# Turning two blocks of routed rows in one tile slot, a zero fill placed after two swaps, and a first norm in uneven groups

## The chip, the cores and the metric

The kernel runs on one core of one Trainium2 chip. The metric is the device time of one execution in microseconds (us), the median of three runs. The engines are TensorE (PE, with its weight loads shown apart as PEld), VectorE (DVE), ScalarE (ACT), GpSimd (POOL) and SyncE (SP), which here only issues DMAs. Each engine works through its own instructions in order and waits on semaphores for the others.

## The reference, cut to what matters

The input is 4 sequences of 256 tokens with 256 features: 1024 rows, which the kernel handles as 8 tiles of 128 rows.

```
x  = L0_attn_hidden_states                       # (4, 256, 256)
xn = layernorm(x)
s  = latent_attention(xn)                        # 16 heads, RoPE on 64 of 192 columns, causal softmax
g  = silu(gated_attention(xn))                   # 16 heads of 16 columns, shared key and value per token
x  = x + s * g
xn = layernorm(x)
s  = log_space_recurrence(xn)                    # k = xn @ W_z, h~ = xn @ W_h, cumulative sum over features,
                                                 # cumlogsumexp over time, normed over everything, layernorm
g  = silu(moe(xn))                               # router picks 1 of 8 experts; routed + shared expert
x  = x + s * g
```

In the mixture of experts each token's row is scaled by sigmoid(top logit) and goes through one expert (256 -> 2 x 512, silu(g) * u, -> 256); every row also goes through the shared expert.

## The kernel before

Every engine has one hand-written stream; what stands in one `@block` is executed by that engine in exactly that order.

**Start.** SP loads `x` in four pieces of two tiles (semaphores `s_x0` to `s_x3`), then the weights. DVE takes a piece at a time: `variance(k)` (bn_stats for two tiles, bn_aggr for two, one tensor_scalar into `ve`), then `normed_rows(k - 1)` for the piece before. POOL raises `ve` to the power -1/2 in between (`rows_root`, line 884, semaphore `s_rstd`). PE turns each tile's normed rows (`rows_turned`, line 1284) and, from the third tile on, multiplies them with `w_in` (`inputs`, line 1297).

**Latent attention.** For every pair of heads `n` the rotary part of the queries is copied to `raw` (ACT line 1070), and SP's `swap(n, h)` (line 395) copies 4 x 32 partitions of it to `rot` with neighbours exchanged, h = 0 and 1 for the two halves of the tokens. POOL multiplies `raw` by the cosine (`cosine`, line 907), DVE `rot` by the sine (`sine`, line 561), and DVE adds both (`rotated_a`, `rotated_b`, lines 569 and 572). Units of scores are worked off beside this: PE scores, DVE maximum (line 247), ACT exp (line 280), DVE reciprocal (line 262), POOL scaling (line 270), PE turn (line 236). Between the swaps of pair 0 and of pair 1 SP clears the DRAM buffer `sorted_rows`: one small DMA for the last column (line 408) and one of 1920 KB for the rest (line 410), whose source `no_keys` POOL has zeroed by a memset (line 924, semaphore `s_kz`).

**Routing.** After the second norm DVE works out for each token which expert it takes and at which row it stands in `sorted_rows` (`pos_i`, line 718, semaphore `s_pos`). Around it stands `k_rows(h)` (lines 681 and 682), which moves the recurrence's k out of PSUM: `k_rows(0)` before the router's work, `k_rows(1)` (n = 4 and 5) between the gate and the ranks. POOL scales the rows (`gated(t)`, lines 970 and 971) and writes them one tile at a time with an indirect DMA (line 983; `s_scat0` counts tiles 0 to 3, `s_scat1` tiles 4 to 7). The scaled rows of tiles 0 to 3 lie at the end of `y`, those of tiles 4 to 7 in four buffers of `MB`. Tiles 6 and 7 are scaled only after the first indirect DMA, since their buffers overlap weights that PE still reads.

**Experts.** PE then goes through M = 23 slots `m`: the shared expert on tiles 0 to 4 (m = 0 to 4), then 15 blocks of 128 sorted rows (A0 = 5, m = 5 to 19), then the shared expert on tiles 5 to 7. In slot m PE does `gate_up(m)` (line 1625), `turn_inner(m - 1)` (line 1284), `rows_in(k)` for the block of slot m + 2 (also line 1284: two transposes of the block's rows `xb[k % 2]`), `down(m - 2)` (line 1643) and a `piece(m)` of the recurrence; the first of these pieces is a cumulative sum over the features (line 1662) in slot 4. So `rows_in(0)` stands in slot 3 and `rows_in(1)` in slot 4. ACT does Silu (line 1256), copies turned block rows out of PSUM (`rows_in`, line 1210) and does its piece; in slot 3 its `rows_in(0)` comes last, after the piece (a natural logarithm, line 1226). DVE does `inner_rows` (line 732), in slots 1 to 4 `inner_turned` (line 738), `row_numbers` (line 758), `out_rows` (line 753) and its piece (line 792 in slot 3). The turned rows of all blocks use PSUM bank 7, as the cumulative sums do; `bank7` makes PE wait until ACT has emptied it. SP loads blocks 0 and 1 (line 447) once all eight indirect DMAs have landed, and block k from 2 on once block k - 2 has been turned and its row numbers have been read.

## Time and profile before

| | us |
|---|---|
| median of 3 runs | 462.59 (461.51 to 463.27) |
| the profiled execution, its time | 463.57 |
| the profiled execution, its span | 460.9 |
| PE busy | 438.6 (95% of the span) |
| DVE busy | 312.4 (68%) |
| ACT busy | 265.2 (58%) |
| POOL busy | 196.3 (43%) |

The span runs from the first to the last instruction; 2.67 us of the profiled execution's time lie around it. Times in the rows further down are counted from the span's start. Busy shares are means over stages with different limits, so a change is read in the stretch in which it acts.

### The profile page before, as it was taken

Reading aid. Unit: us, or ns where it says so; the run is one execution under the profiler, and the core shown is the slowest. Engines: PE = TensorE matmul, PEld = TensorE weight load, DVE = VectorE, ACT = ScalarE, POOL = GpSimd, SP = SyncE. Lnnn points to the kernel's source line nnn. Section 1 sums busy time; section 2 is a strip of 40 time slices with the busy share of each in tenths; the row PEclk is TensorE's granted clock in tenths of the full one; section 3 lists DMA queues with packets and bytes.
Section 4 is the critical chain, followed back from the end, with each engine's and each line's share of the span. In section 5 each row is a group of like instructions: output and inputs, shape, how many; then the busy total and the mean of one; then the engine's idle time right before and its main releaser. Section 6 shows DMA issues by size and latency. Waiting matters only on the chain.

```text
span 460.9 us, 8155 instructions
## 1 busy us (share of the span) xinstructions
PE 438.6 (95%) x2408; PEld 297.3 (64%) x2408; DVE 312.4 (68%) x1050; ACT 265.2 (58%) x677; POOL 196.3 (43%) x275
## 2 busy tenths in 40 slices
PE   3999998999999999999999999999799999999995
PEld 2775555666766766777777778754465666666654
DVE  5099688677678678889889885865464267323767
ACT  2453616667767766778787863268942267336113
POOL 2059338768877758651111000137601473232220
PEclk9999999999999999999999999999899999999999
DMA  8891270658658110010000004899400011110023
GB/s 273 209 281 44 48 204 12 91 89 99 91 81 105 46 27 22 2 47 1 4 1 1 2 2 165 276 393 395 142 22 24 26 45 46 47 46 24 23 82 125
DMA packets 35786, 42.17 MB, mean 91 GB/s; under 512 B 10176, under 2 KB 29760, under 8 KB 35232
## 3 DMA queue, kind: packets, MB, share of 16 engines
q1 hardware_dynamic: 34496, 38.58, 32.3%
q0 software_dynamic: 1104, 3.02, 1.8%
q8 instruction: 20, 0.33, 0.3%
q14 instruction: 22, 0.18, 0.1%
q10 hardware_dynamic: 144, 0.07, 0.1%
HBM read 27.22 MB, written 6.04 MB: 72 GB/s over the span
## 4 chain that ended last, share of the span: by engine, by line
PE 72%; DVE 10%; DMA 5%; ACT 4%; issue 4%; POOL 3%; SPq 2%; DVEq 0%; ACTq 0%; POOLq 0%
PE ps L1625 14%; PE ps L1643 7%; PE ps L236 7%; PE ps L1517 6%; PE ps L229 6%; PE ps L1284 5%; PE ps L228 5%; PE ps L1407 4%; PE ps L1356 3%; PE ps L1320 3%; DMA R<-R 2%; PE ps L1297 2%; PE ps L1454 2%; POOL sorted_rows L983 2%; ACT MB L280 2%
## 5 line engine op out<-in xcount | busy, mean ns | idle before, releaser
L270 POOL TENSOR_SCALAR MB<-MB,ri 128x128 f32<-128x128 f32 (+1 forms) x128 | 69.3, 553 | 34.2 <-DVE ri L262 33.7
L280 ACT ACTIVATE MB<-MB,mx 128x128 f32<-128x128 f32 (+1 forms) x128 | 57.1, 447 | 46.2 <-DVE mx L247 46.0
L280 ACT ACTIVATE R<-R,mx 128x128 f32<-128x128 f32 (+1 forms) x128 | 50.6, 447 | 12.2 <-DVE mx L247 11.9
L247 DVE CUSTOM_DVE_ANT_0 MB<-ps,tables 128x128 f32<-128x128 f32 (+1 forms) x128 | 40.3, 352 | 23.8 <-PE ps L229 23.6
L1625 PE MATMUL ps<-EXP,rope_feat 128*128 x120 | 54.1, 594 | 0.0
L732 DVE TENSOR_TENSOR MB<-MB,ps 128x512 f32<-128x512 f32 x23 | 15.8, 686 | 49.4 <-ACT MB L1256 28.1
L1256 ACT ACTIVATE MB<-ps 128x512 f32<-128x512 f32 x23 | 13.7, 597 | 60.7 <-PE ps L1625 60.6
L247 DVE CUSTOM_DVE_ANT_0 R<-ps,tables 128x128 f32<-128x128 f32 (+1 forms) x128 | 40.3, 354 | 7.8 <-PE ps L229 7.5
L256 DVE COPY EXP<-ps 128x384 f32<-128x384 f32 x80 | 43.7, 548 | 1.8 <-PE ps L236 1.8
L1625 PEld LDWEIGHTS ps<-EXP,rope_feat 128*128 128x128 f32 x120 | 22.5, 190 | 23.8 <-issue 23.4
L1021 POOL DMA_INDIRECT token_rows<-MB,row_i x15 | 16.6, 1106 | 49.8 <-DVE MB L753 49.3
L1356 PE MATMUL ps<-EXP,y 128*128 128x512 f32 x64 | 33.3, 602 | 3.9 <-ACT xnT L1078 2.6
L1517 PE MATMUL ps<-SH,EXP 128*128 128x256 f32 x128 | 34.1, 382 | 0.0
L236 PE MATMUL ps<-ident,MB 128*128 128x128 f32 x192 | 31.6, 273 | 1.6 <-POOL MB L270 1.6
L236 PE MATMUL ps<-ident,R 128*128 128x128 f32 x192 | 31.3, 273 | 0.3 <-DVE EXP L256 0.3
L884 POOL TENSOR_TENSOR rstd<-ve,half_neg 128x2 f32<-128x2 f32 x12 | 8.8, 729 | 51.9 <-DVE ve L482 51.9
L936 POOL CAST QS<-EXP 128x256 fp32r (+1 forms) x32 | 11.9, 400 | 44.3 <-PE ps L229 44.3
L907 POOL TENSOR_TENSOR R<-R,rope_feat 128x512 f32<-128x512 f32 x16 | 24.8, 1549 | 12.7 <-DMA R<-R 12.7
L236 PEld LDWEIGHTS ps<-ident,MB 128*128 128x128 f32 x192 | 24.7, 141 | 8.4 <-POOL MB L270 2.6
L1625 PE MATMUL ps<-SH,xnT 128*128 128x512 f32 x64 | 29.2, 603 | 0.0
L1643 PE MATMUL ps<-EXP,MB 128*128 x120 | 28.5, 380 | 0.7 <-DVE MB L753 0.7
L1357 PE MATMUL ps<-q_tail,w_tail 128*128 128x512 f32 x32 | 25.4, 794 | 0.0
(256 smaller groups left out, 1021.3 us busy)
## 6 DMA issues: line engine op xcount, KB each, us to landing
EXP<-in_w_gu SPq DMA_DIRECT2D x8, 1024.0 KB, 13.0
R<-R SPq DMA_DIRECT2D x64, 64.0 KB, 2.0
EXP<-in_w_dn SPq DMA_DIRECT2D x8, 512.0 KB, 12.3
EXP<-in_w_nope SPq DMA_DIRECT2D x1, 2048.0 KB, 10.9
EXP<-in_w_o SPq DMA_DIRECT2D x1, 2048.0 KB, 13.1
EXP<-xn SPq DMA_DIRECT2D x16, 128.0 KB, 4.6
EXP<-EXP SPq DMA_DIRECT2D x16, 128.0 KB, 4.8
MB<-sorted_rows SPq DMA_DIRECT2D x15, 128.5 KB, 2.0
```

The costliest lines, as they stand in the source:

```text
L229: nc.tensor.matmul(bank[:, P:WIDE], c.q_of(odd, j, 2 * b + 1), c.k_of(j, b, S), start=True, stop=True)\
L236: last = nc.tensor.transpose(ps[:, TB[l % 2], k * P:(k + 1) * P], c.prob[l % c.prob_depth][:, k * P:(k + 1) * P], ident[:, :])
L247: last = nc.vector.tensor_tensor_reduce(out=c.scr[l % c.scr_depth][:, lo:hi], in0=ps[:, c.banks[u % c.depth], lo:hi], in1=mask[:, lo:hi], ...
L256: nc.vector.tensor_copy(c.turned(l), ps[:, TB[l % 2], 0:WIDE]).then_inc(c.s_pt, 1)
L270: last = nc.gpsimd.tensor_scalar(v[:, lo:hi], v[:, lo:hi], ri[:, at, k + q:k + q + 1], 1.0, ALU.mult, ALU.mult)
L280: last = nc.scalar.activation(c.prob[l % c.prob_depth][:, lo:hi], c.scr[l % c.scr_depth][:, lo:hi], ACT.Exp, bias=c.least(l, q), scale=-1. ...
L907: tt(v, v, rope_feat[:, 0, :].unsqueeze(1).broadcast_to([P, 2, S]), ALU.mult).then_inc(sem("s_cosine"), 1)
L1356: mm_(ps[:, QB[h], :], wcat0[:, n, at:at + P], qaT0[:, h * 512:(h + 1) * 512], start=True, stop=False)
L1357: mm_(ps[:, QB[h], :], tail[:, at:at + P], q_tail[:, 0, h * 512:(h + 1) * 512], start=False, stop=False)
L1517: ins = mm_(ps[:, bank, q * D:(q + 1) * D], xcT[:, n, t:t + P], wo_abs[:, n, :], start=(n == 0), stop=(n == NP - 1))
L1625: last = mm_(ps[:, bank, :], rows(k), weight(m, k * 2 * FF + w * FF, FF), start=(k == 0), stop=(k == 1))
L1643: last = mm_(ps[:, down_bank(m), 0:D], innT_sb[m % 2][:, k * P:(k + 1) * P], weight(m, DK * 2 * FF + k * D, D), start=(k == 0), stop=(k == 3))
```

## The change

Three edits in one.

The first norm: the pieces of `x` are no longer (2, 2, 2, 2) tiles but (1, 2, 2, 3). DVE's order changes with it: in each group the norm of the group before now stands between bn_stats and bn_aggr; before it stood behind the tensor_scalar of the same group.

The zero fill: SP issues the 1920 KB fill of `sorted_rows` behind both swaps of pair 1, not ahead of them, and POOL's memset that it waits for stands ahead of the two cosines of pair 0, not behind them.

The routed rows: the scaled rows of tiles 0 to 5 lie in `y`, those of tiles 6 and 7 in `ob[0]` and `ob[1]`, which overlap nothing that is still in use, so POOL scales all eight tiles ahead of the first indirect DMA. `out_rows` of tile 1 waits for the first four indirect DMAs and that of tile 5 for the last four (before, tile 3 waited for the first four). DVE does `k_rows` for n = 5 behind `pos_i` and no longer ahead of it. Block 0 is turned in slot 4, together with block 1, and into the bank of inner rows that is free there (bank 4); only block 1 takes bank 7. ACT and DVE follow: both blocks' copies and row numbers stand in slot 4.

```diff
-        gated_rows = [yflat[:, NT * D - (4 - t) * RW:NT * D - (3 - t) * RW] for t in range(4)] + ob
+        gated_rows = [yflat[:, NT * D - (6 - t) * RW:NT * D - (5 - t) * RW] for t in range(6)] + ob[0:2]
...
-        blocks_in = lambda m: (m + 2 - A0,) if A0 - 2 <= m < A0 + NBLK - 2 else ()
+        blocks_in = lambda m: (0, 1) if m == A0 - 1 else (m + 2 - A0,) if A0 <= m < A0 + NBLK - 2 else ()
+        rows_bank = lambda k: B7 if k else BT[(A0 - 1) % 2]
+        FIRST = ((0, 1), (1, 3), (3, 5), (5, 8))
...
-            eng.wait_ge(sem("s_kz"), 1)
-            eng.dma_start(free_rows[:, :, 0:D], zeros.unsqueeze(1).broadcast_to([P, NBLK, D]))\
-               .then_inc(sem("s_cleared"), 16)
             for n in range(1, NP):
                 swap(n, 0)
                 swap(n, 1)
+                if n == 1:
+                    eng.wait_ge(sem("s_kz"), 1)
+                    eng.dma_start(free_rows[:, :, 0:D], zeros.unsqueeze(1).broadcast_to([P, NBLK, D]))\
+                       .then_inc(sem("s_cleared"), 16)
...
+            for k, (lo, hi) in enumerate(FIRST):
                 dve.wait_ge(sem(f"s_x{k}"), 16)
-                variance(k, x_res)
+                for t in range(lo, hi):
+                    last = nc.vector.bn_stats(st[:, t, :], x_res[:, t, :])
+                link(last)
                 if k >= 1:
-                    normed_rows(k - 1, k, "s_xn0")
-            normed_rows(3, 4, "s_xn0")
+                    first_normed(k - 1)
+                for t in range(lo, hi):
+                    last = nc.vector.bn_aggr(mv[:, t, :], st[:, t, :])
+                link(last)
+                tsc(ve[:, lo:hi], mv[:, lo:hi, 1], 1e-5, None, ALU.add).then_inc(sem("s_var"), 1)
+            first_normed(3)
...
-            k_rows(0)
+            k_rows(0, 1)
...
-            k_rows(1)
+            k_rows(4)
...
             nc.vector.tensor_copy(pos_i[:, :], small[:, 26, :]).then_inc(sem("s_pos"), 1)
+            k_rows(5)
...
-                    if m == 3:
-                        dve.wait_ge(sem("s_scat0"), 64)
+                    if tile_of(m) in (1, 5):
+                        dve.wait_ge(sem(f"s_scat{tile_of(m) // 4}"), 64)
...
-            for t in range(NT - 2):
+            for t in range(NT):
                 gated(t)
             pool.wait_ge(sem("s_pos"), 1)
             for t in range(NT):
-                if t == 1:
-                    pool.wait_ge(sem("s_khp"), 8)
-                    gated(NT - 2)
-                    gated(NT - 1)
                 pool.wait_ge(sem("s_xg"), t + 1)
...
-                if m > A0 - 2:
-                    for k in blocks_in(m):
-                        rows_in(k)
+                for k in blocks_in(m):
+                    rows_in(k)
...
-                if m == A0 - 2:
-                    rows_in(0)
...
                 pe.wait_ge(sem(f"s_xb{k % 2}"), 16 * (k // 2 + 1))
-                bank7("s_xbT_sb", k + 1)
-                tr(ps[:, B7, 0:P], xb[k % 2][:, 0:P])
-                tr(ps[:, B7, P:2 * P], xb[k % 2][:, P:2 * P]).then_inc(sem("s_xbT"), 1)
+                if k == 0:
+                    pe.wait_ge(sem("s_hT_sb"), A0 - 2)
+                else:
+                    bank7("s_xbT_sb", k + 1)
+                tr(ps[:, rows_bank(k), 0:P], xb[k % 2][:, 0:P])
+                tr(ps[:, rows_bank(k), P:2 * P], xb[k % 2][:, P:2 * P]).then_inc(sem("s_xbT"), 1)
```

TensorE around slots 3 and 4, before. L1625 is gate_up, L1284 on MB the turning of inner rows (4 transposes) and of block rows (2 for each block), L1643 down, L1662 the first cumulative sum; the row of L1625 at the top is slot 3's.

```order
L1625 MATMUL ps<-SH,xnT 128x512 x4
L1284 MATMUL ps<-ident,MB 128x128 x6
L1643 MATMUL ps<-SH,MB 128x256 x4
L1625 MATMUL ps<-SH,xnT 128x512 x4
L1284 MATMUL ps<-ident,MB 128x128 x6
L1643 MATMUL ps<-SH,MB 128x256 x4
L1662 MATMUL ps<-R,upper 128x512
```

The same place of TensorE in the changed kernel, where the lines are 1635 (gate_up), 1294 (transposes), 1653 (down) and 1675 (cumulative sum).

```order
L1635 MATMUL ps<-SH,xnT 128x512 x4
L1294 MATMUL ps<-ident,MB 128x128 x4
L1653 MATMUL ps<-SH,MB 128x256 x4
L1635 MATMUL ps<-SH,xnT 128x512 x4
L1294 MATMUL ps<-ident,MB 128x128 x8
L1653 MATMUL ps<-SH,MB 128x256 x4
L1675 MATMUL ps<-R,upper 128x512
```

The two transposes of block 0 have moved one slot later, past slot 3's down and slot 4's gate_up.

GpSimd around the first indirect DMAs, before; COPY and TENSOR_SCALAR together are one `gated(t)`, and the first four rows here are tiles 4 and 5.

```order
L970 COPY MB<-tokens 128x1
L971 TENSOR_SCALAR MB<-xn,small 128x256
L970 COPY MB<-tokens 128x1
L971 TENSOR_SCALAR MB<-xn,small 128x256
L983 DMA sorted_rows<-y,pos_i 1920x257
L970 COPY MB<-tokens 128x1
L971 TENSOR_SCALAR MB<-xn,small 128x256
L970 COPY MB<-tokens 128x1
L971 TENSOR_SCALAR MB<-xn,small 128x256
L983 DMA sorted_rows<-y,pos_i 1920x257 x3
L983 DMA sorted_rows<-MB,pos_i 1920x257 x4
```

The same place of GpSimd in the changed kernel, where `gated` is lines 987 and 988 and the indirect DMA is line 996.

```order
L987 COPY y<-tokens 128x1
L988 TENSOR_SCALAR y<-xn,small 128x256
L987 COPY MB<-tokens 128x1
L988 TENSOR_SCALAR MB<-xn,small 128x256
L987 COPY MB<-tokens 128x1
L988 TENSOR_SCALAR MB<-xn,small 128x256
L996 DMA sorted_rows<-y,pos_i 1920x257 x6
L996 DMA sorted_rows<-MB,pos_i 1920x257 x2
```

The scaling of tiles 6 and 7 has moved ahead of the first indirect DMA, and nothing stands between the eight of them.

## Rows read from the trace of the kernel before

**Rows 1.** The page: busy us of each engine (share of the span) and instructions.

```profile
PE 438.6 (95%) x2408; PEld 297.3 (64%) x2408; DVE 312.4 (68%) x1050; ACT 265.2 (58%) x677; POOL 196.3 (43%) x275
```

**Rows 2.** Waits of PE, whole span: waited for, us in total, times, longest.

```profile
PE ps L1284 <- DVE xn L488: 7.8, 2, 7.2
...
PE ps L1284 <- DMA MB<-sorted_rows: 2.3, 1, 2.3
...
PE ps L1643 <- DVE MB L753: 0.7, 1, 0.7
```

**Rows 3.** The chain that ended last, slots 3 to 5: start us, us, what.

```profile
323.84 4.33 DMA sorted_rows<-MB,pos_i
328.22 2.07 DMA MB<-sorted_rows
...
330.77 2.84 PE ps L1643 x8
333.61 4.01 PE ps L1625 x8
...
338.28 1.73 PE ps L1643 x8
340.01 0.86 PE ps L1662 x2
340.87 3.43 PE ps L1625 x8
```

**Rows 4.** Busy us by stretch (from:to, length, PE to POOL, granted clock, DMA).

```profile
71.65:73.58 1.93, 0.01 (x2) 0.03 (x1) 1.88 (x7) 1.88 (x7) 1.93 (x4) 1.00 0.00 0
...
331.25:334.85 3.60, 3.60 (x8) 2.36 (x7) 1.77 (x4) 3.57 (x4) 0.00 (x0) 0.53 0.12 37
```

**Rows 5.** Timeline of ACT, slots 3 to 5: start, us, line, operation.

```profile
331.69 1.28 ACT L1226 ACT_TABLE_LOAD   x1
332.98 1.92 ACT L1226 ACTIVATE R<-R 128x2056 f32<-128x2056 f32 x1
...
344.33 0.60 ACT L1256 ACTIVATE MB<-ps 128x512 f32<-128x512 f32 x1 [2.77 <-PE ps L1625]
344.83 0.38 ACT L1210 ACTIVATE rope_feat<-ps 128x256 f32<-128x256 f32 x1
```

**Rows 6.** Timeline of DVE, routing and slots 2 and 3.

```profile
307.93 0.74 DVE L681 TENSOR_SCALAR R<-ps,bz 128x512 f32<-128x512 f32 x1
...
309.25 0.38 DVE L705 TENSOR_SCALAR small<-iota 128x8 f32<-128x8 f32 x1
...
327.82 0.42 DVE L753 COPY y<-ps 128x256 f32<-128x256 f32 x1
...
334.93 2.30 DVE L792 TENSOR_TENSOR R<-R 128x2056 f32<-128x2056 f32 x1 [0.86 <-ACT R L1226]
```

**Rows 7.** Timeline of POOL, last scaling, first and second indirect DMA.

```profile
309.68 0.48 POOL L971 TENSOR_SCALAR MB<-xn,small 128x256 f32<-128x256 f32 x1
312.38 1.22 POOL L983 DMA_INDIRECT sorted_rows<-y,pos_i  x1 [2.22 <-DVE pos_i L718]
...
315.00 1.06 POOL L983 DMA_INDIRECT sorted_rows<-y,pos_i  x1 [0.17 <-POOL MB L971]
```

**Rows 8.** Timeline at the start: first bn_stats, PE's third tile.

```profile
4.35 0.75 DVE L477 BATCH_NORM_STATS2 st<-x_res 128x6 f32<-128x256 f32 x2 [3.38 <-DMA x_res<-in_x]
...
8.88 0.69 PE L1284 MATMUL ps<-ident,xn 128*128 128x128 f32 x2 [0.60 <-DVE xn L488]
```

**Rows 9.** DMA issues: count, KB each, median us to landing.

```profile
sorted_rows<-EXP SPq DMA_DIRECT2D x1, 1920.0 KB, 8.9
...
ident<-in_c_ident ACTq DMA_DIRECT2D x1, 64.0 KB, 3.0
```

**Rows 10.** Timeline of DVE in the first units of scores.

```profile
69.81 0.95 DVE L561 TENSOR_TENSOR R<-R,rope_feat 128x512 f32<-128x512 f32 x1 [0.52 <-DMA R<-R]
...
74.41 1.40 DVE L569 TENSOR_TENSOR xnT<-R 64x1024 f32<-64x1024 f32 x1 [0.87 <-POOL R L907]
```

More of the change, by code:

```diff
@@ L359, in _ @@
             load = lambda s, dst, src: eng.dma_start(dst, src).then_inc(sem(s), 16)
[L360 to L361 removed]
+            for h, (lo, hi) in enumerate(FIRST):
+                load(f"s_x{h}", x_res[:, lo:hi, :], x_v[:, lo:hi, :])
             kview = lambda w: w.rearrange("(k p) c -> p k c", p=P)
```

23 lines of the change are left out of this document (13 added, 10 removed).

## The prediction, made before the changed kernel had run

> **What bounds the kernel now.** I read the busy times first [rows 1]: PE works 438.6 of 460.9 us, so outside its few gaps nothing but less PE work makes the kernel faster. Then the list of PE's waits [rows 2]: 7.8 us for the first normed rows (7.2 until the first tile, 0.6 before the third) and one of 2.3 us for the load of the first sorted block; a third gap, of 1.93 us in the first units of scores, is in the busy times by stretch [rows 4]. The change touches all three. The chain of waits [rows 3] gives the wait for the block its place: the last indirect DMA is issued at 323.84 and lands 4.33 later, SP then loads block 0 (2.07), and PE, which had turned slot 2's inner rows by 328.0, stands until 330.33. The same view [rows 4] shows a second cost of the gap at the block: from 331.25 to 334.85 the granted clock is 0.53, in effect 1.2 GHz, after PE had done nothing for 2.3 us. It is back at 2.4 GHz in slot 4.
>
> **What the gap costs today.** Slot 3's down takes 2.84 us against 1.73 in slot 4, and slot 4's gate_up 4.01 against 3.43 in slot 5 [rows 3]: 1.11 + 0.58 = 1.7 us of low clock. With the 2.3 us of standing that is 4.0 us that slot 3 and 4 take beyond their work.
>
> **The routed rows, first part: when block 0 is there.** DVE's k_rows for n = 5 leaves the path to the positions: from 307.93 to 309.25 [rows 6], 1.3 us, so they are ready about 1.3 earlier, near 310.8. POOL must first scale all eight tiles; the sixth ends near 310.2 [rows 7], two more at 0.57 each give 311.3, and the first indirect DMA goes out at about 311.5, where it was 312.38. The second was at 315.00, 2.6 after the first, because two tiles were scaled between them; one behind the other they are about 1.3 apart, so the second comes at 312.8. From the second to the last it took 8.84 us (315.00 [rows 7] to 323.84 [rows 3]), so the last goes out at 321.6 and lands 4.3 later at 326, and block 0 is in SBUF at 328, where it was 330.3. The weight loads of the experts run until then, and the indirect DMAs will share the DMA engines with more of them; that may take back the 2.2 us, and it would cost nothing, since the new place needs the rows only at 333.9.
>
> **The routed rows, second part: what PE does then.** Without the transposes of block 0, slot 3's down follows slot 2's inner rows as soon as DVE has emptied bank 6 (327.82 + 0.42, [rows 6]), so at 328.3. At the high clock: down 1.73 to 330.0, slot 4's gate_up 3.43 to 333.4, eight transposes at 0.11 each to 334.3, slot 4's down 1.73 to 336.0. Then comes the first cumulative sum, which needs bank 7, which now holds block 1's rows until ACT has copied them. ACT's stream is the new limit. It works without a gap up to the logarithm, which ends at 334.9 whatever PE does [rows 5]. Then comes a table load of 1.28 (before, it stood behind block 0's copy) to 336.15, the Silu of slot 4, whose successor starts 0.50 after it (344.33 to 344.83 in slot 5), and the copies of block 0 and block 1, each at most 0.38: 336.15 + 0.50 + 0.27 + 0.38 = 337.3. I take 0.27 for the first, because consecutive copies overlap by about 0.1 as the Silu does with its copy. So PE stands from 336.0 to 337.3, and the cumulative sum runs from there; before it began at 340.01 in the chain, with 1.02 for the first instruction behind a wait in place of 0.86. **The routed rows give 340.0 - 337.3 - 0.2 = 2.5 us.** Behind this point PE's list of waits has only one, of 0.7 us [rows 2], for its own results' way through DVE near the end; so the gain stays. The bounds: 4.0 if ACT were not in the way, and 2.5 less 1.7 = 0.8 if the new gap of 1.3 us brings the low clock back at the old price. Against that stands [rows 4]: from 71.65 to 73.58 PE did nothing for 1.93 us, and the clock stayed at 1.00 behind it. The new gap is shorter, so I take the high clock.
>
> The added waits have cover. DVE in slot 4 starts its inner rows when its piece of slot 3 has ended, 334.93 + 2.30 = 337.2 [rows 6], reads both row numbers by 338.8, and SP then loads block 2, there at 340.9; PE wants it behind slot 5's gate_up, near 342. That cover is 1.2 us; if it goes, each us beyond costs a us. Tile 1's out_rows waits for the first four indirect DMAs; it stands near 333, and the fourth goes out near 315.4. Turning block 0 into bank 4 waits for inner rows that DVE has copied near 333.0, 0.9 before PE comes. PE's own work is the same: two transposes moved.
>
> One rule of the Trainium skill gives another sum. The trace has a table load of 1.28 us with the logarithm at work right behind it, at 332.98 = 331.69 + 1.29 [rows 5]. The Trainium skill, page "ScalarE: Activation LUTs", section "What ACT_TABLE_LOAD costs", has the same 1283 ns and adds a drain of about 1380 ns to every switch to another set. By that page ACT would finish 1.4 us later and the routed rows would give 1.1 us; by the rows, which show no drain here, they give 2.5, and I keep to the rows.
>
> **The first norm.** The first piece is 128 KB where it was 256. A piece of 256 KB issued at 0.71 was there at 4.33 (DVE starts at 4.35 [rows 8]), 3.6 us; the identity, 64 KB issued at the same time, took 3.0 [rows 9]. In between by size: 3.2, so DVE starts 0.4 earlier; the bounds are 0 and 0.6. The way from there to the third tile's normed rows keeps its length: one tile's bn_stats less (0.37), one tile's norm more (0.37), since tile 2 is now second of its pair. PE's third transpose at 8.88 waits for exactly these rows [rows 8], and behind it PE is busy without a wait until 71.65. **0.4 us**, bounds 0 to 0.6. Tiles 5 to 7 are normed later than now (their group is normed last, near 13.3 at the latest), but PE turns tile 5 only near 15.
>
> **The zero fill.** The swaps of pair 1 wait behind 1920 KB in the queue: DVE stood 0.52 us for the first one at 69.81 [rows 10]. The fill takes 8.9 [rows 9]; without it ahead of them the swaps land well before 69.3. That moves DVE's maxima and ACT's copies up by 0.5, and PE's gap of 1.93 [rows 4] shrinks to 1.4. But the addition at 74.41 waited 0.87 for POOL's cosine [rows 10], and POOL is busy for all of 71.65 to 73.58 [rows 4], with work that started with the first reciprocal, which no swap holds up. DVE's next maximum at 75.8 stands behind that addition, and so do ACT, the copy of `raw` and the swaps of pair 2. So the 0.5 us is given back 4 us later, except for what POOL gains by meeting DVE at other moments. I take **0.1 us**, bounds 0 and 0.5. POOL's memset moves into a stretch in which POOL only waits for the swaps of pair 0, and the fill itself is over some us before the swaps of pair 2, which stand behind the additions just named.
>
> On this the Trainium skill, page "Trainium Architecture — The Big Picture", section "What this means for kernel authors", says that DVE and GpSimd hold their shared SBUF port exclusively and don't split it. By that page POOL's four operations take what DVE's two sines leave them in whatever order they meet, and the zero fill gives 0.0; my 0.1 differs by less than can be measured.
>
> **The sum.** 2.5 + 0.4 + 0.1 = 3.0 us. From the profiled execution (463.57, of which 460.9 is the span) that is 460.6; this execution lies 1.0 above the median of the runs shown, so against 462.59 the forecast is **459.6 us**, 0.65% faster. A measurement of this kernel tells about 0.5% (2.3 us) from no change, so the forecast lies not far above what can be told.
>
> **The rivals.** *The clock falls again* (0.12): PE is idle 1.3 us in front of the cumulative sum, and what follows runs at 1.2 GHz for the 3.6 us seen now. For it: the one gap of 2.3 us did this. Against it: the one of 1.9 us did not. Gain 3.0 - 1.7 = 1.3, time 461.3.
> *ACT is not in the way* (0.08): if ACT's chain shortens, for instance because its functions wait less for DVE once k_rows and the positions are placed otherwise, the whole 4.0 goes; 4.5 with the rest, 458.1. Against it: ACT has no idle time between slot 0's Silu and the logarithm.
> *The side edits give nothing or harm* (0.14): only the 2.5 us or somewhat less are seen, 460.1 to 460.6, near the limit of what can be told.
> *The stall only moves* (0.04): the change does not do what it says, since the indirect DMAs share the engines with the weights and block 0 lands at 336 or later. It would have to lose 8 us against the 328 worked out. Then PE stands in slot 4 as it did in slot 3; gain about 0.5, 462.1.
> *Slower* (0.04): the low clock after the new gap lasts longer than now. At half clock every 2 us cost 1. The gain of 3.0 is eaten up from 6.0 us at 1.2 GHz, where 3.6 were seen; if slots 5 and 6 (13 us) all ran so, it would be 6.5 lost and 466.1.
>
> **How the numbers follow.** The forecast with the 0.2 or so that its terms may be off by has 0.58. The range should leave out no more than 2 in 10: from 457.9 (ACT not in the way) to 461.5 (the clock falls again); outside are the moved stall, slower, and part of the spread of the median itself. Faster by over 0.5% means below 460.3: the forecast and the ACT case make 0.66, with a part of the side-edit case 0.70, less 0.02 for the spread of the medians: 0.68. Slower by over 0.5% has 0.03, the rest, 0.29, is within 0.5%.
>
> **What would show it.** In the profile of the changed kernel PE's wait for the load of sorted rows is gone from the list; a wait of 1.0 to 1.6 us for ACT's copy of turned rows stands in front of the first cumulative sum, with the granted clock at 1.00 behind it; this sum starts 2.5 us plus the gain of the start earlier than 340.0. The last indirect DMA is issued before 322. PE's third transpose starts near 8.5. DVE's first sine of pair 1 has no wait for a DMA, but its addition still waits for POOL. The prediction is wrong if PE's gap in slot 4 is over 2 us, if the clock falls behind it, or if PE waits for block 2.

## The result, and the profile after

| | before | after |
|---|---|---|
| median, us (range, runs) | 462.36 (461.51 to 463.27, 4) | 459.49 (459.0 to 459.92, 4) |
| ratio, 95% interval | 1 | 0.9937 (0.9915 to 0.9959) |
| profiled execution, us | 463.57 | 459.92 |
| its span, us | 460.9 | 457.8 |
| mean granted clock | 0.996 | 0.999 |

The kernel is 0.63% faster, 2.9 us; the forecast was 459.6. A later comparison, on 6 and 17 runs, gave 0.9922 (0.9901 to 0.9943). The ratios use fast runs alone; one run of before (1552 us) and one of experiment 7 (471.61 us) were slow and are left out of them.

The page of the kernel after, busy times (before: [rows 1]):

```profile
PE 437.8 (96%) x2408; PEld 295.9 (65%) x2408; DVE 312.2 (68%) x1050; ACT 265.1 (58%) x677; POOL 195.9 (43%) x275
```

PE has as many instructions as before and only 0.8 us less busy time; the other 2.3 us of the span are idle time that is gone. PE's waits over the whole span, kernel after (before: [rows 2]):

```profile
PE ps L1294 <- DVE xn L498: 6.7, 2, 5.5
...
PE ps L1675 <- ACT rope_feat L1223: 1.1, 1, 1.1
...
PE ps L1653 <- DVE y L769: 0.4, 1, 0.4
```

The wait of 2.3 us for the sorted rows has left the list. A wait of 1.1 us for ACT's copies of turned rows has come, and one of 0.4 for DVE's emptying of bank 6. The wait for the first norm is 1.1 us shorter.

**Where the time went, by three marks on PE's timeline.** The scores of unit 0 start at 65.90 before and 64.82 after, 1.08 sooner. The first tile's gate and up start at 310.99 and 309.74, 1.25 sooner: so the stages with the zero fill add 0.2. The gate and up of block 0 start at 340.70 and 337.45, 3.25 sooner: the routed rows add 2.0. That is all of it; behind this mark the two kernels run alike. The marks are these lines of PE's timeline, first of the kernel before, then of the kernel after (the last line, 337.45, stands further down):

```profile
310.99 7.03 PE L1625 MATMUL ps<-SH,xnT 128*128 128x512 f32 x16
...
330.61 3.00 PE L1643 MATMUL ps<-SH,MB 128*128 128x256 f32 x8
...
339.84 1.02 PE L1662 MATMUL ps<-R,upper 128*128 128x512 f32 x2
340.70 3.60 PE L1625 MATMUL ps<-EXP,rope_feat 128*128 x8
```

```profile
309.74 7.03 PE L1635 MATMUL ps<-SH,xnT 128*128 128x512 f32 x16
```

**The start.** Kernel after, the DMA issues of the first 10 us (line, count, KB each, us to landing), then DVE's and PE's timelines (before: [rows 8, 9]):

```profile
x_res<-in_x SPq DMA_DIRECT2D x1, 128.0 KB, 2.5
ident<-in_c_ident ACTq DMA_DIRECT2D x1, 64.0 KB, 2.7
```

```profile
3.25 0.43 DVE L504 BATCH_NORM_STATS2 st<-x_res 128x6 f32<-128x256 f32 x1 [2.27 <-DMA x_res<-in_x]
...
6.11 0.75 DVE L504 BATCH_NORM_STATS2 st<-x_res 128x6 f32<-128x256 f32 x2 [0.42 <-DMA x_res<-in_x]
```

```profile
7.37 1.12 PE L1294 MATMUL ps<-ident,xn 128*128 128x128 f32 x4 [1.24 <-DVE xn L498]
```

The first piece lands in 2.5 us, not in the 3.2 that I took, and DVE starts 1.1 sooner. It then has to wait 0.42 for the third group, which it did not in the profile of before.

**The first scores.** DVE's timeline, kernel after (before: [rows 10]):

```profile
68.12 0.67 DVE L576 TENSOR_TENSOR R<-R,rope_feat 128x512 f32<-128x512 f32 x1
...
73.27 1.39 DVE L584 TENSOR_TENSOR xnT<-R 64x1024 f32<-64x1024 f32 x1 [1.82 <-POOL R L924]
```

The swaps of pair 1 are no longer waited for, and PE's idle time there is 1.05 us where it was 1.93. But the addition now waits 1.82 us for POOL's cosine, where it waited 0.87.

**The routed rows.** The chain that ended last, kernel after, slots 3 to 5 (start us, us, what; before: [rows 3]):

```profile
331.73 1.92 ACT R L1239
333.67 1.28 ACT L1269
334.96 0.60 ACT MB L1269
336.25 1.10 PE ps L1675 x2
```

The chain ran through the indirect DMAs, the load of the block and PE; now it runs through ACT: table load, logarithm, table load, Silu, copies. The copies on ACT's timeline (before: [rows 5]) and the same stretch on PE's, kernel after:

```profile
335.46 0.66 ACT L1223 ACTIVATE rope_feat<-ps 128x256 f32<-128x256 f32 x2
```

```profile
327.13 1.97 PE L1653 MATMUL ps<-SH,MB 128*128 128x256 f32 x8 [0.37 <-DVE y L769]
...
332.37 1.04 PE L1294 MATMUL ps<-ident,MB 128*128 128x128 f32 x8
...
336.25 1.10 PE L1675 MATMUL ps<-R,upper 128*128 128x512 f32 x2 [1.12 <-ACT rope_feat L1223]
337.45 3.69 PE L1635 MATMUL ps<-EXP,rope_feat 128*128 x8
```

Busy times by stretch, kernel after (columns as in [rows 4]), over the slots that ran at 0.53 before, over the new gap, and behind it:

```profile
331.30:334.90 3.60, 3.60 (x19) 2.54 (x17) 1.99 (x3) 3.57 (x3) 0.00 (x0) 1.00 0.00 0
335.00:336.30 1.30, 0.18 (x2) 0.08 (x1) 1.27 (x2) 1.11 (x3) 0.11 (x1) 1.00 0.00 0
336.30:340.50 4.20, 4.10 (x9) 1.66 (x10) 3.67 (x6) 0.60 (x1) 0.00 (x0) 1.00 0.20 63
```

The granted clock is 1.00 in all three (2.4 GHz); the gap of 1.12 us didn't bring 1.2 GHz back. POOL's timeline, kernel after, the first two and the last indirect DMA (before: [rows 3, 7]):

```profile
310.31 1.22 POOL L996 DMA_INDIRECT sorted_rows<-y,pos_i  x1 [0.18 <-issue]
311.83 0.96 POOL L996 DMA_INDIRECT sorted_rows<-y,pos_i  x1 [0.30 <-issue]
...
320.77 0.96 POOL L996 DMA_INDIRECT sorted_rows<-MB,pos_i  x1 [0.30 <-issue]
```

They go out 2.1 to 3.2 us sooner, yet in this profile SP issues the load of block 0 at 327.00, only 1.2 sooner than before, no more than the whole kernel is ahead there.

### The profile page after: what moved, and what is told of

Read it like the earlier page. It is cut to its first block, busy times and chain, and to the rows that moved or that the text cites. A ratio compares the mean times of both kernels' runs of the same rounds, so it can differ in the third digit from the quotient of the medians.

```text
span 457.8 us, 8158 instructions
## 1 busy us (share of the span) xinstructions
PE 437.8 (96%) x2408; PEld 295.9 (65%) x2408; DVE 312.2 (68%) x1050; ACT 265.1 (58%) x677; POOL 195.9 (43%) x275
## 4 chain that ended last, share of the span: by engine, by line
PE 78%; ACT 7%; DVE 6%; issue 4%; DMA 2%; POOL 1%; SPq 1%; DVEq 0%; ACTq 0%
PE ps L1635 14%; PE ps L236 7%; PE ps L1653 6%; PE ps L1527 6%; PE ps L229 6%; PE ps L1294 6%; PE ps L228 4%; PE ps L1366 4%; PE ps L1417 4%; PE ps L1551 3%; PE ps L1330 3%; PE ps L1307 2%; PE ps L1464 2%; ACT MB L280 2%; PE ps L1324 2%
## 5 line engine op out<-in xcount | busy, mean ns | idle before, releaser
L900 POOL TENSOR_TENSOR rstd<-ve,half_neg 128x2 f32<-128x2 f32 (+2 forms) x12 | 8.5, 709 | 52.0 <-DVE ve L485 44.6
```

## The experiments

All ratios are to the kernel before, run in the same comparison. "Block mark" below is the time from the start of the first tile's gate and up to that of block 0's, on PE's timeline: 29.71 us in the profile of before, 27.71 in that of after.

**1. The first norm alone.** The kernel before with the four groups of 1, 2, 2 and 3 tiles.

```diff
+        FIRST = ((0, 1), (1, 3), (3, 5), (5, 8))
...
-                load(f"s_x{h}", x_res[:, 2 * h:2 * h + 2, :], x_v[:, 2 * h:2 * h + 2, :])
+                load(f"s_x{h}", x_res[:, lo:hi, :], x_v[:, lo:hi, :])
```

> The kernel before with the first norm in groups of 1, 2, 2 and 3 tiles, and nothing else of the change. In the profile of the changed kernel PE's third transpose came 1.1 us earlier than before, where the prediction had 0.4, and the distance was still 1.08 us when the first scores began. My theory: the smaller first piece lands about 1 us earlier (128 KB in 2.5 us, not 3.2), PE has no wait behind its third transpose, so all of it stays; 1.1 us faster, ratio 0.9977. The rival: the 1.1 us comes from the other edits or from the spread between executions (the whole prologue shifts), and this edit alone gives the predicted 0.4 us, ratio 0.9991.

462.32 us, ratio 0.9985 (0.9966 to 1.0003). PE's timeline of this kernel:

```profile
8.45 2.59 PE L1311 MATMUL ps<-MB,xnT 128*128 128x336 f32 x4 [0.34 <-DMA MB<-in_w_in]
...
329.74 0.44 PE L1298 MATMUL ps<-ident,MB 128*128 128x128 f32 x2 [2.49 <-DMA MB<-sorted_rows]
```

The input projections start at 8.45, now held by the landing of their weights: in this profile a still smaller first piece would give nothing. Over all profiles of this case they start at 8.94 to 9.37 (7 kernels without the edit, mean 9.10) and at 7.77 to 8.87 (7 with it, mean 8.33), so the edit gives 0.8 us there, which agrees with 0.0015 x 463 = 0.7. The interval of the ratio holds both the theory (0.9977) and the rival (0.9991) and touches 1, so the runs alone don't settle the size. At the first scores the same two groups have means of 65.62 and 64.38, 1.2 apart, but kernels with the same start spread over 1.4 us there (64.70 to 66.13 without the edit), so the 1.08 read from two profiles further up is uncertain by as much.

The second row has a surprise: PE stood 2.49 us for the block, and the clock did *not* fall behind it; the block mark is 28.21. In this execution it fell elsewhere, behind the gap in the first units of scores. PE's timeline, then the busy times behind the gap:

```profile
71.74 1.48 PE L1370 MATMUL ps<-EXP,y 128*128 128x512 f32 x2 [1.94 <-ACT xnT L1092]
```

```profile
71.74:76.50 4.76, 4.76 (x16) 3.43 (x17) 2.49 (x8) 2.48 (x9) 2.85 (x4) 0.64 0.00 0
```

The granted clock is 0.64 in the mean of this stretch, 0.57 from 74 to 76, and what stands there takes 5.0 us where it took 3.4 in the profile of before, behind an equal gap of 1.93 us. The profile of experiment 3 shows the same: a gap of 1.95 us, and 0.55 to 0.59 from 74 to 78.

**2. The zero fill alone.** The kernel before with the fill issued behind the swaps of pair 1.

```diff
-            eng.dma_start(free_rows[:, :, 0:D], zeros.unsqueeze(1).broadcast_to([P, NBLK, D]))\
...
                 swap(n, 1)
+                if n == 1:
+                    eng.wait_ge(sem("s_kz"), 1)
+                    eng.dma_start(free_rows[:, :, 0:D], zeros.unsqueeze(1).broadcast_to([P, NBLK, D]))\
```

> The kernel before with the zero fill behind the swaps of pair 1 and its memset ahead of the cosines, and nothing else. Theory: DVE's first sine of pair 1 loses its wait of 0.5 us, PE's gap of 1.93 us near 71.65 shrinks by about 0.8, but DVE's addition still waits for POOL's cosine, so that of this at most 0.3 us is left at 100 us; time the same as before (ratio 0.9995). Rival: the swaps were the bound there, and the 0.5 us and more stay to the end (ratio 0.9985, scores of the later units 0.7 us earlier).

462.80 us, ratio 0.9997 (0.9978 to 1.0015). DVE's timeline of this kernel:

```profile
73.13 1.39 DVE L570 TENSOR_TENSOR xnT<-R 64x1024 f32<-64x1024 f32 x1 [1.80 <-POOL R L908]
```

The wait for the swaps goes (DVE's sine at 68.01 waits for nothing), and the same addition waits for POOL in its place. Over all profiles the stages from the first scores to the first tile's gate and up take 244.51 to 245.44 us with this edit (7 kernels, mean 244.97) and 244.89 to 245.39 without it (6 kernels, mean 245.06), leaving out experiment 1, whose clock fell there early on and which took 246.15. So by its mechanism the edit gives 0.1 us, and the runs can't tell that from nothing. What it also does is shrink PE's gap there from up to 1.95 us to 1.04 or 1.05 us in all seven profiles that have it, and none of these shows a fall of the clock behind the gap. The mean granted clock on record for each run agrees: it is 0.994, the value of experiment 3's profile, or less in 16 of 74 runs of before and in none of the 46 runs with the edit (after, experiments 2 and 8 to 12). Whether that is worth anything in the median is open: the kernel of this experiment shows no gain.

**3. The routed rows alone.** The kernel before with the new place of blocks 0 and 1 and the earlier scaling and positions.

```diff
-        blocks_in = lambda m: (m + 2 - A0,) if A0 - 2 <= m < A0 + NBLK - 2 else ()
+        blocks_in = lambda m: (0, 1) if m == A0 - 1 else (m + 2 - A0,) if A0 <= m < A0 + NBLK - 2 else ()
+        rows_bank = lambda k: B7 if k else BT[(A0 - 1) % 2]
```

> The kernel before with the third edit alone (rows scaled ahead of the first indirect DMA, k_rows for n = 5 behind the positions, blocks 0 and 1 turned in slot 4). Theory: PE loses the wait of 2.3 us for block 0 and the low clock behind it, and gets a wait of about 1.1 us for ACT's copies in front of the first cumulative sum; slot 5's gate_up starts 1.9 to 2.0 us earlier than in the kernel before (where the prediction had 2.5), ratio 0.9958. Rival: the clock gives back nothing and the gain is the 2.3 less 1.1 of waiting, 1.2 us, ratio 0.9974.

460.62 us, ratio 0.9955 (0.9937 to 0.9973), block mark 27.73, clock 1.00 from the fourth tile's slot on. PE's timeline of this kernel:

```profile
337.18 1.10 PE L1660 MATMUL ps<-R,upper 128*128 128x512 f32 x2 [1.12 <-ACT rope_feat L1208]
```

This part carries the change: 2.1 of the 2.9 us. The three parts alone add up to 0.15 + 0.03 + 0.45 = 0.63%, what they give together, each part with an interval of about 0.18 to either side.

**4. The place alone.** The kernel before with blocks 0 and 1 turned in the fifth tile's slot, block 0 in the bank of inner rows, and nothing else. Both lists of blocks and the bank are as in experiment 3, `k_rows` and `gated` as before; on PE:

```diff
-                bank7("s_xbT_sb", k + 1)
+                if k == 0:
+                    pe.wait_ge(sem("s_hT_sb"), A0 - 2)
+                else:
+                    bank7("s_xbT_sb", k + 1)
```

> The kernel before, with only the place of the turns of blocks 0 and 1 changed to that of the kernel after (both in the fifth tile's slot, block 0 in a bank of inner rows); positions, scalings and the transfers to the sorted rows stand as before, so they come 3.1 us later than in the kernel after. Theory: the place is what takes the idle time away; the load of the blocks lands near 331.5, ahead of the turns at 332.4, so PE doesn't wait for it, and the ratio is that of both edits together or 0.1 per cent worse: 0.9955 to 0.997, first block's gate and up 27.7 to 28.3 us after the first tile's. Rival: without the earlier transfers the wait only moves with the turns to the fifth slot (0.8 to 1.5 us for the rows, and as much later the copies by ScalarE): ratio 0.998 to 1.000.

461.23 us, ratio 0.9971 (0.9954 to 0.9987), block mark 27.72, as with both parts. The wait is the same too:

```profile
337.01 1.10 PE L1663 MATMUL ps<-R,upper 128*128 128x512 f32 x2 [1.11 <-ACT rope_feat L1211]
```

**5. The earlier scaling alone.** The kernel before with all eight tiles scaled ahead of the positions, `k_rows` for n = 5 behind the positions, and the waits of `out_rows` that go with them.

```diff
-            for t in range(NT - 2):
+            for t in range(NT):
                 gated(t)
...
-            k_rows(1)
+            k_rows(4)
```

> The kernel before, with only the earlier scaling of the rows (all eight tiles ahead of the positions, so that the transfers to the sorted rows start some 3 us earlier); blocks 0 and 1 are turned where they were. Theory: the load of the blocks waits until the rows have landed in DRAM, and that is bound by the expert weights that share the DMA engines, not by the issue: with the earlier scaling the load was issued 16.3 us after the first tile's gate and up in one kernel and 17.3 us in another, without it 17.2 us in two. So PE's wait ahead of the turn of block 0 shrinks from 2.3 us to no less than 1.4 us, and the ratio is 0.998 to 1.000. Rival: the 3 us come through, the wait goes and the ratio is that of both edits together, 0.9955.

461.92 us, ratio 0.9984 (0.9967 to 1.0002). The chain that ended last, of this kernel (before: [rows 3]):

```profile
322.07 5.95 DMA sorted_rows<-MB,pos_i
328.06 2.03 DMA MB<-sorted_rows
```

and PE's timeline:

```profile
330.14 0.44 PE L1281 MATMUL ps<-ident,MB 128*128 128x128 f32 x2 [2.07 <-DMA MB<-sorted_rows]
```

The last indirect DMA goes out 1.8 us sooner than in before (322.07 against 323.84) and takes 5.95 us where that took 4.33, so in this profile 1.6 of the 1.8 us are given back. The 16 DMA engines are busy without a pause until 324 in both, with the experts' weights; that this load is the cause is argued, since no run takes the weights away. Over all profiles the return is larger than here: counted from the first tile's gate and up, SP issues the load of block 0 at 16.26 to 17.37 in the eight kernels with the earlier scaling (mean 16.8) and at 17.20 to 17.69 in the six without it (mean 17.3). So the earlier scaling brings the rows 0 to 1 us sooner, not 3.

A single profile doesn't show what the new place is worth. Here PE stands 2.07 us and the clock stays at 1.00, and the block mark is 27.78 (338.82 less 311.04), as early as with the place moved (27.72). Over the three profiles whose clock didn't fall behind the wait (28.21, 28.05 and 27.78) the mean is 28.0, so against such executions the new place gains 0.3 us; the remaining 1.7 of its 2.0 us is the low clock that doesn't come. The mean granted clock on record for every run bears this out: it is 0.998 or more in 9 of 12 runs of experiment 4, in 2 of 28 of before beside them, and in 1 of 12 here (4 of 17 of before beside them). The ratio of 0.9984 has an interval that touches 1.

**6. The order of the first norm without the small group.** The kernel before with the new order on DVE and groups of 2, 2, 2, 2.

```diff
+        FIRST = ((0, 2), (2, 4), (4, 6), (6, 8))
```

> The kernel before with the new order of the first norm (sums of a group, then the rows of the group before it, then its mean and variance), but with the groups of before (2, 2, 2, 2 tiles, 256 KB each). Theory: what helps in the first norm is the small first piece, which lands sooner; with 256 KB in front the first sums of DVE start at 4.0 to 4.35 us as before, PE's first turns at 8.0 or later, its inputs at 8.9 to 9.4, and the ratio to before is 0.999 to 1.001. Rival: the order of DVE alone brings the gain (one reciprocal root waits less): inputs at 8.5 or earlier, and the same ratio as the norm edit had (0.9985).

462.24 us, ratio 0.9996 (0.9977 to 1.0015); DVE starts at 4.00, PE's first turns at 6.77 (sooner than the 8.0 I expected, which was wrong for before too: 7.19), its inputs at 9.14. The order gives nothing that can be measured; the size of the first piece does it. This kernel's profile, too, has the idle time of 2.34 us for the block and no clock fall behind it (block mark 28.05).

**7. Two useless matmuls in the idle time.** The kernel before with

```diff
+                    if m == A0 - 2:
+                        pe.wait_ge(sem("s_k_sb"), 4)
+                        for _ in range(2):
+                            mm_(ps[:, B7, :], ones[:, :], SH[:, 0:512], start=True, stop=True)
```

> The kernel before, with two matmuls (128x512, fp32) whose result nobody reads ahead of the turning of block 0's rows in the fourth tile's slot, where PE stands idle for 2.3 us for the transfer of those rows. They take about 1.7 us of that idle time and delay nothing. Theory: the idle time costs more than itself in those executions in which the granted clock falls to 0.5 behind it (about 1.6 us more); with the two matmuls the clock stays at 1.00 behind it, so first block's gate and up come 28.0 to 28.5 us after the first tile's instead of 29.7 to 30.2, and the median falls by as much as the share of executions with a fall allows: ratio 0.9965 to 0.999. Rival: the clock falls in hardly any of the untraced executions, or the matmuls delay the turns: ratio 1.000 to 1.001.

461.15 us, ratio 0.9973 (0.9954 to 0.9991). PE's timeline of this kernel:

```profile
327.72 1.88 PE L1697 MATMUL ps<-SH,ones 128*128 128x512 f32 x4
330.21 0.44 PE L1284 MATMUL ps<-ident,MB 128*128 128x128 f32 x2 [0.61 <-DMA MB<-sorted_rows]
330.49 1.89 PE L1643 MATMUL ps<-SH,MB 128*128 128x256 f32 x8
```

PE gets the rows no sooner, does more work, and the kernel is 0.27% (1.2 us) faster. What it saves can only come behind that: here the down takes 1.89 us, where it took 3.00 in the profile of before, and the block mark is 28.04. The busy times by stretch show both outcomes with an idle PE. First the kernel of experiment 6 (clock high behind 2.34 us of nothing):

```profile
328.00:330.20 2.20, 0.00 (x0) 0.00 (x0) 0.22 (x1) 2.18 (x2) 2.20 (x1) 1.00 0.42 111
330.20:334.70 4.50, 4.36 (x16) 2.95 (x17) 1.68 (x4) 4.46 (x4) 0.30 (x1) 1.00 0.12 32
```

then the kernel of experiment 2 (clock low behind 2.9 us):

```profile
330.00:333.00 3.00, 3.00 (x9) 2.43 (x9) 1.35 (x3) 2.97 (x3) 0.00 (x0) 0.55 0.06 14
```

So the price of this idle time is itself plus, in part of the executions only, 1.7 us of low clock (29.71 against 28.04). The untraced times of the kernel before agree: of 78 in the four comparisons, 28 lie between 460.7 and 462.4 (mean 461.6) and 50 between 462.6 and 464.4 (mean 463.5), 1.9 apart. The two groups are not cleanly apart (the cut at 462.5 is mine), and the runs have no clock by stretch, only their mean. It points the same way: of the 74 runs of before in the last three comparisons, the ten with a mean of 0.998 or more (no fall of this size) all lie in the lower group, and all 48 of the upper group have 0.996 or less. But 16 of the lower group have 0.995 or 0.996, so a fall doesn't always cost the full 1.9 us, or it came elsewhere. That the upper group is the one with the fall at this place is argued, not shown.

**8. The logarithm replaced.** The kernel after with a copy in the place of ACT's logarithm in the fourth tile's slot.

```diff
-                    A(e1, e1, ACT.Ln, bias=1.0).then_inc(sem("s_e2"), 1)
+                    A(e1, e1, ACT.Copy).then_inc(sem("s_e2"), 1)
```

> The kernel after, with ScalarE's natural logarithm in the fourth tile's slot replaced by a copy, so that the softplus of the last layer, and with it the output, is wrong. Nothing else is changed; the two table loads around the logarithm, 1.28 us each, go too. Theory: in the kernel after, what PE waits for ahead of the first block's gate and up (1.12 us before the cumulative sum) is ScalarE, which comes late with the copies of the turned rows because logarithm and table loads stand before Silu; without them that wait goes, and only the reading of the expert's number stays: first block's gate and up 27.0 to 27.3 us after the first tile's (27.7 with the logarithm), time 458.3 to 459.2, ratio to before 0.990 to 0.9925. Rival: the rows themselves come late (their transfer or DVE's sums), then the wait stays at about 1 us under another name and the ratio is the one of the kernel after, 0.9937.

457.89 us, ratio 0.9911 (0.9884 to 0.9938), block mark 26.09. PE's timeline of this kernel:

```profile
334.09 1.02 PE L1675 MATMUL ps<-R,upper 128*128 128x512 f32 x2
334.94 3.60 PE L1635 MATMUL ps<-EXP,rope_feat 128*128 x8
```

With the logarithm and the two table loads gone nothing is waited for in this stretch. ACT is what PE waits for in the kernel after, not the rows. The mark fell by 1.6 us, 0.5 more than the wait of 1.12, and more than I had expected: I thought that the reading of the expert's number would stay, and it is hidden too.

**9. Block 1 in the second half of block 0's bank.** The kernel after; bank 7 is then free for the cumulative sum.

```diff
-        rows_bank = lambda k: B7 if k else BT[(A0 - 1) % 2]
+        rows_bank = lambda k: BT[(A0 - 1) % 2] if k < 2 else B7
+        rows_at = lambda k: D if k == 1 else 0
```

> The changed kernel with one more step: block 1 is turned into the second half of bank 4, beside block 0, so that bank 7 is free and the first cumulative sum need not wait for ACT's copies; slot 4's inner rows, which use bank 4 next, wait for both copies instead. Theory (ACT's chain is what PE waits for, and only through bank 7): the sum of 0.86 us runs inside the gap, and PE's next wait is slot 5's gate_up for the copy of block 0, about 0.9 us of idle less: 1.1 to 1.4 us faster than the changed kernel, ratio to the kernel before 0.991. Rival (PE would wait there anyway, for the expert's number, block rows or the weights): no difference from the changed kernel, ratio 0.9937.

459.47 us, ratio 0.9922 (0.9891 to 0.9953), block mark 27.33. PE's and ACT's timelines of this kernel:

```profile
335.81 1.02 PE L1679 MATMUL ps<-R,upper 128*128 128x512 f32 x2
337.89 3.70 PE L1638 MATMUL ps<-EXP,rope_feat 128*128 x8 [1.06 <-DVE MB L749]
```

```profile
336.29 0.66 ACT L1224 ACTIVATE rope_feat<-ps 128x256 f32<-128x256 f32 x2
```

The sum runs in the gap, but the gate and up come only 0.38 us sooner. The trace puts the wait down to DVE's L749, but its product (the fifth tile's inner rows) is read only by the turns behind these matmuls. The copies start at 336.29, and the gate and up 1.60 after that. Between them stands `value_load` of the expert's number, which is issued behind the wait for the copy.

**10. The same with the number read one slot earlier.** Beside experiment 9's edit:

```diff
+                if m == A0 - 1:
                     pe.wait_ge(sem("s_eid"), 1)
+                    read_expert(A0)
                 gate_up(m)
```

> The kernel with block 1's rows in the second half of block 0's bank, and beside it PE's reading of the first block's expert number one slot earlier (ahead of the fifth tile's gate and up), ahead of the wait for ScalarE's copies. Theory: without it, 0.9 us lay between the end of the last copy and the first block's gate and up, where a PE instruction that waits for a copy otherwise starts 0.1 to 0.2 us after its end; the reading stood in that gap. Read earlier, the gate and up start 0.1 to 0.3 us after the last copy, 26.6 to 26.9 us after the first tile's (27.33 without), ratio 0.990 to 0.9925. Rival: the reading is hidden anyway and what remains is the wait for copies alone: 27.3 us, and the same ratio as without (0.9922 in the other comparison; the kernel after 0.9937).

458.33 us, ratio 0.9907 (0.9885 to 0.9929), block mark 26.30. PE's and ACT's timelines of this kernel:

```profile
334.26 1.02 PE L1684 MATMUL ps<-R,upper 128*128 128x512 f32 x2
335.33 3.70 PE L1643 MATMUL ps<-EXP,rope_feat 128*128 x8
```

```profile
334.75 0.66 ACT L1224 ACTIVATE rope_feat<-ps 128x256 f32<-128x256 f32 x2
```

From the start of the copies to the gate and up it is 0.58 us, where it was 1.60; the mark is even 0.3 earlier than I had expected at best. Nothing but the place of the reading differs from experiment 9, so the reading behind a wait costs 1.0 us. This settles experiment 9.

**11. The copies ahead of the Silu.** The kernel after with one thing moved on ACT, in the fifth tile's slot.

```diff
+                if m == A0 - 1:
+                    for k in blocks_in(m):
+                        rows_in(k)
                 A(act_sb[m % 2], ps[:, BG[m % 2], :], ACT.Silu).then_inc(sem("s_silu"), 1)
-                for k in blocks_in(m):
+                for k in blocks_in(m) if m > A0 - 1 else ():
                     rows_in(k)
```

> The kernel after, with one thing moved: in the fifth tile's slot ScalarE copies the turned rows of blocks 0 and 1 before it loads the table and takes the Silu of that tile, not behind. Theory: the copies need no table load and their turns are done at about 333.4, so they end at 334.4 instead of 336.1, the cumulative sum runs without a wait, the reading of the expert's number is hidden, and the Silu, 0.7 us later, is wanted only behind the first block's gate and up, which take 3.4 us. Gate and up of the first block 26.1 to 26.4 us after the first tile's (27.7 in the kernel after), no clock fall, and a ratio to before of 0.989 to 0.992, 0.997 to the kernel after. Rival: the later Silu makes DVE and so the next turn late by 0.7 us, and half of the gain is lost: ratio 0.992 to 0.9935.

458.34 us, ratio 0.9899 (0.9878 to 0.9921), block mark 26.09, the same as with the logarithm taken out. ACT's and PE's timelines of this kernel:

```profile
331.54 1.92 ACT L1239 ACTIVATE R<-R 128x2056 f32<-128x2056 f32 x1
333.36 0.64 ACT L1223 ACTIVATE rope_feat<-ps 128x256 f32<-128x256 f32 x2
334.01 1.28 ACT L1272 ACT_TABLE_LOAD   x1
```

```profile
335.63 3.60 PE L1638 MATMUL ps<-EXP,rope_feat 128*128 x8
339.48 0.88 PE L1297 MATMUL ps<-ident,MB 128*128 128x128 f32 x6 [0.25 <-DMA MB<-sorted_rows]
```

Counted from the first tile's gate and up, the copies end 1.9 us sooner than in the kernel after, the Silu starts 0.55 later, and nobody waits for it. What comes last next is the load of block 2, 0.25 us. In the same comparison the kernel after gave:

**12. The kernel after again.** No edit.

> The kernel after once more, unchanged, in the same comparison as the three others, so that the version with the copies first is compared with it directly: ratio to before 0.993 to 0.995, gate and up of the first block 27.5 to 27.9 us after the first tile's, the wait of 1.1 us for ScalarE's copies ahead of the cumulative sum, no fall of the clock between 325 and 345 us.

459.21 us, ratio 0.9922 (0.9901 to 0.9943), block mark 27.72, the wait of 1.12 us as in its first profile. By the means of 6 runs each (458.42 and 459.42) the version with the copies first is 1.0 us faster, give or take 0.8 (95%, from the spread of the runs). It computes all of the reference, and so does that of experiment 10; the two can't be told apart (458.34 and 458.33, ratios 0.9899 and 0.9907). Moving one loop by two lines gives about a third of what the whole change gave.

## Why the prediction was right, point by point

**The result.** 459.6 forecast, 459.49 measured, well inside the range; the side (faster by over 0.5%) was right. Two of the three terms of the sum were off by 0.3 to 0.7 us, in opposite directions, and the total owes some of its closeness to that.

**What bounds the kernel** was right: only PE's idle time and the low clock could be won, and all of the 3.25 us came out of the three gaps named and the low clock behind one of them.

**Routed rows, when block 0 is there: a step that failed.** "The last goes out at 321.6 and lands 4.3 later at 326, and block 0 is in SBUF at 328." On the time base of before (1.25 us added to after's) the last went out at 322.0, close to the forecast, but the load of block 0 was issued at 328.25, where before it was at 328.22: nothing gained. Experiment 5 shows where it went, 5.95 us to land in the place of 4.33; over eight profiles 0 to 1 us is gained, 0.6 in the mean, where 2.2 was forecast. The prediction had said that the DMA engines' other load might take back the 2.2 us, and that it would cost nothing; both held. The edit to POOL's and DVE's order bought nothing that could be told from no change.

**Routed rows, what PE does then: right to 0.2 us.** Shifted by the 1.25 us of the earlier stages, the marks of after are down at 328.4 (forecast 328.3), turns at 333.6 (333.4), cumulative sum at 337.5 (337.3). That ACT takes the place of the DMA as the last to come was the chief claim; experiments 8 and 11 show it, by removing its cause and by moving the copies around it.

**The term of 2.5 us measured 2.0 (profiles) and 2.1 (experiment 3).** The 0.5 has three parts. Mis-sized by 0.2 was "with 1.02 for the first instruction behind a wait in place of 0.86", the 0.2 that I took off for what follows the wait: from the cumulative sum to the gate and up it took 1.20 us, not 1.02. PE's reading of the expert's number, hidden as long as PE's sequencer runs ahead, is exposed behind any wait. Experiments 9 and 10 price it at 1.0 us, of which the cumulative sum covers the greater part in the kernel after. Another 0.2 is the sum itself: it began at 337.5 (time base of before) and not at 337.3, since the copies ended 0.1 later than worked out and PE started 0.13 us behind their end. The last 0.2 is a reading: the chain puts the sum of before at 340.01, PE's timeline at 339.84.

**The clock.** "1.11 + 0.58 = 1.7 us of low clock" was right for an execution in which the clock falls (29.71 against 28.04). That it is paid in every execution was taken from one profile and is wrong: three of the five profiles with that idle time of over 2 us (experiments 1, 5 and 6; not before and experiment 2) show none. Against an execution of before without the fall the routed rows give 0.3 us and not 2.0 (27.72 against a mean of 28.0), so most of the term is the clock; the medians of before, 462.4 to 463.3, lie in or close to the upper group, and the 1.7 us was thus rightly in the sum by luck. The rival that the clock falls again behind the new gap didn't come: 1.00 behind it in all four profiles with that gap (after, experiments 3, 4 and 12). But the reason given against it, that the clock stayed up behind the gap of 1.93 us, was one execution too: behind the same gap of 1.94 and 1.95 us it fell in experiments 1 and 3. So the gap of 1.93 us was no ground for taking the high clock; that the shorter new gap kept it is what the four profiles show, and the argument was lucky.

**On the table load** the Trainium skill, page "ScalarE: Activation LUTs", section "What ACT_TABLE_LOAD costs", adds about 1380 ns of drain to each switch of sets. The trace of after has the load at 333.67 and the Silu at work at 334.96, 1.29 us later, as the trace of before had it for the logarithm: no drain shows here. By the page the routed rows would have given 1.1 us; experiment 3 has 2.1.

**The first norm: forecast 0.4, bounds 0 to 0.6; measured 1.1 in the profile, 0.8 on the mean of 14 profiles (1.2 at the first scores), 0.7 untraced.** The step that failed here is "in between by size: 3.2": the 128 KB landed in 2.5 us, 0.2 sooner than the 64 KB of the identity. These three landing times don't lie on a line through their sizes; and the profile of before that I started from had its first piece late (DVE at 4.35; 3.92 to 4.12 in other kernels with the same piece).

**The zero fill: forecast 0.1, measured 0.2 (profiles) and 0.1 (experiment 2).** The mechanism was as told: the 0.5 us at the swaps comes back as a longer wait for POOL's cosine, 0.87 to 1.82. PE's gap shrank to 1.05 us, where I had 1.4. What the working left out is that this gap, too, can be followed by a low clock (experiments 1 and 3), which the edit seems to prevent. The Trainium skill, page "Trainium Architecture — The Big Picture", section "What this means for kernel authors", has DVE and GpSimd hold their shared port exclusively, and by it the edit gives 0.0; the measured ratio of 0.9997 (0.9978 to 1.0015) can't tell 0.0 from 0.1.

**What stays open.** Why the clock falls behind some idle stretches of PE (1.94, 1.95, 2.3 and 2.9 us) and not behind others of the same length (1.93, 2.1, 2.3 and 2.5 us): I found nothing in the profiles that tells them apart. Also open is what the zero fill is worth through the falls that it prevents, and how much of the norm's 0.7 to 1.2 us is the edit.

## What to carry to other kernels

When a wait is removed, work out which engine comes next to that point and write down its whole queue there: here a table load and a Silu stood in front of two short copies, and putting the copies first, which need no table, was worth 1.0 us more. A read of a register value cost nothing here where PE's sequencer was ahead and 1.0 us behind a wait, so issue it before the wait. Idle time of PE can cost more than its length, and one profile doesn't tell whether it did: compare several before calling a gap cheap or dear. A transfer made earlier under a busy DMA may land when it always did, and moving the work that waits for it is the surer edit.

## What the runs showed of the hardware that I had not expected

- Idle time of PE of 2.3 and 2.9 us was followed by a granted clock of 0.53 to 0.55 (1.2 GHz) for 3 us or more, and idle time of 2.1 to 2.5 us in three other profiles by 1.00 (2.4 GHz), and two matmuls of no use in that idle time make the kernel 1.2 us faster (experiment 7).
- A shorter gap can do the same: idle time of 1.94 and 1.95 us was followed by 0.55 to 0.59 (1.2 GHz; experiments 1 and 3), 1.93 us in the profile of before by 1.00.
- An indirect DMA of the same rows took 5.95 us to land when issued 1.8 us earlier, and 4.33 before: earlier by 1.8, landed earlier by 0.2 (experiment 5). In other profiles with the earlier issue up to 1 us of it came through.
- 128 KB, first in its queue, landed in 2.5 us, and the 64 KB of the identity issued beside it in 2.7.
- The reading of one number from SBUF into a register of PE took 1.0 us behind a wait and nothing ahead of it (experiments 9 and 10).
